# Mixture-of-experts blocks with stationary weights, transposed up products and a ring for chosen weights

## The edit

The hidden tile is made transposed: chunks of 128 columns of the up weights are stationary and the transposed block moves, so that the result has hidden channels on the partitions and can be the stationary side of the down product as it is. The transposes of the hidden tile and their copies go, and the pipeline has depth 3. In layer 1 the bias now lies along the partitions and is added inside the Gelu, one call for each chunk of 128. For the 15 register-chosen blocks of each layer the weights are no longer read from the resident copy with a register address; SyncE loads them from DRAM into a ring of four buffers.

```diff
-DEPTH = 4
+DEPTH = 3
+STAGED = 4
+STAGE_LAG = 5
+W0, W1 = 2 * M0 + M0, 2 * M1 + M1 // 128
...
+        w_all = [sb("w_one_sb", [P, E0, W0]), sb("w_two_sb", [P, E1, W1])]
+        staged = sb("staged", [P, STAGED, W1])
...
+        def weights_of(m, b):
+            return w_all[m][:, b, :] if b < EXP[m] else staged[:, (b - EXP[m]) % STAGED, :]
+
+        def weights_there(eng, m, b):
+            j = b - EXP[m]
+            if j >= 0:
+                eng.wait_ge(w_staged[m][j % STAGED], 16 * (j // STAGED + 1))
...
# SyncE
-            sp.dma_start(b1_sb[:], b1.partition_broadcast(P)).then_inc(w1_in, 16)
...
+                for i in range(NBLK[m] + STAGE_LAG):
+                    if i < NBLK[m]:
+                        b = i
...
+                        if b >= XSLOTS:
+                            sp.wait_ge(y_done[m], b - XSLOTS + 1)
...
+                        sp.dma_start(xblk[:, b % XSLOTS, :], src).then_inc(blk_in[m][b % XSLOTS], 16)
+                    if i - STAGE_LAG >= EXP[m]:
+                        b = i - STAGE_LAG
+                        j = b - EXP[m]
+                        load_values(mybir.EngineType.SP, m, b, blk_e, EXP[m] - 1, e_of_blk)
+                        if j >= STAGED:
+                            sp.wait_ge(down_mm[m], b - STAGED + 1)
+                        sp.dma_start(staged[:, j % STAGED, 0:WIDE[m]], (w_one, w_two)[m][:, bass.ds(e_of_blk.pop(b), 1), :]
+                                     ).then_inc(w_staged[m][j % STAGED], 16)
...
# ScalarE, layer 1 (in layer 0 only the copy of hidT goes)
-                    nc.scalar.activation(hid[:, b % 2, :], act_in[:, b % 2, :], ACT.Gelu).then_inc(act_done[1], 1)
...
-                    nc.scalar.copy(hidT[:, b % 2, :, :], bank[4 + b % 2][:]).then_inc(hidT_done[1], 1)
+                    for c in range(M1 // P):
+                        nc.scalar.activation(hid[:, b % 2, c * P:(c + 1) * P], bank[2 + b % 2][:, c * P:(c + 1) * P], ACT.Gelu,
+                                             bias=w[:, 2 * M1 + c:2 * M1 + c + 1]).then_inc(act_done[1], 1)
...
# VectorE, layer 1
-                    nc.vector.tensor_tensor(act_in[:, b % 2, :], bank[2 + b % 2][:], b1_sb[:, bass.ds(e, 1), :],
-                                            ALU.add).then_inc(biased[1], 1)
...
# TensorE
                     if 1 in parts:
                         b = i - 1
-                        mm(bank[2 + b % 2][:, 0:UP[m]], xblkT[:, b % 2, :], up[:, bass.ds(e, 1), :], start=True, stop=True).then_inc(up_mm[m], 1)
...
+                        w = weights_of(m, b)
+                        weights_there(pe, m, b)
...
+                        for c in range(ups):
+                            ins = mm(bank[2 + b % 2][:, c * P:(c + 1) * P], w[:, c * P:(c + 1) * P], xblkT[:, b % 2, :], start=True, stop=True)
+                        ins.then_inc(up_mm[m], 1)
...
                     if 3 in parts:
                         b = i - 3
-                        for c in range(HIDT[m]):
-                            ins = tr(bank[4 + b % 2][:, c * P:(c + 1) * P], hid[:, b % 2, c * P:(c + 1) * P], ident[:])
...
-                    if 4 in parts:
-                        b = i - 4
...
-                            ins = mm(bank[6 + b % 2][:, 0:C], hidT[:, b % 2, c, :], down[:, bass.ds(e_down, 1), c, :],
-                                     start=c == 0, stop=c == HIDT[m] - 1)
+                        for c in range(downs):
+                            if m == 1:
+                                pe.wait_ge(act_done[1], downs * b + c + 1)
+                            ins = mm(bank[4 + b % 2][:, 0:C], hid[:, b % 2, c * P:(c + 1) * P], w[:, (ups + c) * P:(ups + c + 1) * P],
+                                     start=c == 0, stop=c == downs - 1)
                         ins.then_inc(down_mm[m], 1)
```

More of the change, by code:

```diff
@@ L54, with program @@
 NCOL = _at
-def program(nc, x_tok, cols, rows, w01, wo, w12, b1, b2, out):
+def program(nc, x_tok, cols, rows, w_one, w_two, b2, out):
     fp32, bf16, i32, u32 = mybir.dt.float32, mybir.dt.bfloat16, mybir.dt.int32, mybir.dt.uint32
@@ L79, in program @@
         row_b = sb("row_b", [P, 2, C])
[L80 to L86, removed]
+        w_all = [sb("w_one_sb", [P, E0, W0]), sb("w_two_sb", [P, E1, W1])]
+        staged = sb("staged", [P, STAGED, W1])
+        zeros = staged[:].rearrange("p s m -> p (s m)")[:, 0:ZERO]
         b2_sb = sb("b2_sb", [P, E1, C])
@@ L165, in program @@
         hid = sb("hid", [P, 2, M1])
-        hidT = sb("hidT", [P, 2, M1 // P, P])
         ysum = sb("ysum", [P, 2, C])
@@ L213, in program @@
         blk_in = [sems(f"blk_in{m}_", XSLOTS) for m in range(2)]
-        x_tr, x_copy, up_mm, biased, act_done, hid_done, hid_tr, hidT_done, down_mm, y_done = [
+        w_staged = [sems(f"w_staged{m}_", STAGED) for m in range(2)]
+        x_tr, x_copy, up_mm, act_done, hid_done, down_mm, y_done = [
             [sem(f"{n}{m}") for m in range(2)] for n in
-            ("x_tr", "x_copy", "up_mm", "biased", "act_done", "hid_done", "hid_tr", "hidT_done", "down_mm", "y_done")]
+            ("x_tr", "x_copy", "up_mm", "act_done", "hid_done", "down_mm", "y_done")]
         y_out = [sems(f"y_out{m}_", YSLOTS) for m in range(2)]
@@ L221, in program @@
         x2_done, out_ready, out_done = sem("x2_done"), sem("out_ready"), sem("out_done")
-        NBLK, EXP, UP = (NB0, NB1), (E0, E1), (2 * M0, M1)
-        HIDT = (M0 // P, M1 // P)
+        NBLK, EXP, WIDE = (NB0, NB1), (E0, E1), (W0, W1)
         RT_BANK, RK_BANK = (6, 2), (7, 3)
@@ L265, in _ @@
             for e in range(0, E0, 4):
-                sp.dma_start(w01_sb[:, e:e + 4, :], w01[:, e:e + 4, :]).then_inc(w0_in, 16)
-            for e in range(0, E0, 8):
-                sp.dma_start(wo_sb[:, e:e + 8], wo[:, e:e + 8]).then_inc(w0_in, 16)
+                sp.dma_start(w_all[0][:, e:e + 4, :], w_one[:, e:e + 4, :]).then_inc(w0_in, 16)
             clear_slots(1)
             for e in range(0, E1, 2):
-                sp.dma_start(w12_sb[:, e:e + 2, :], w12[:, e:e + 2, :]).then_inc(w1_in, 16)
+                sp.dma_start(w_all[1][:, e:e + 2, :], w_two[:, e:e + 2, :]).then_inc(w1_in, 16)
@@ L272, in _ @@
             for m in range(2):
                 sp.wait_ge(cleared[m], 16 * (EXP[m] * REGION * ROW // P // ZERO))
-            sp.dma_start(b1_sb[:], b1.partition_broadcast(P)).then_inc(w1_in, 16)
             sp.dma_start(b2_sb[:], b2.partition_broadcast(P)).then_inc(w1_in, 16)
             for m in range(2):
-                row_of_blk = {}
+                row_of_blk, e_of_blk = {}, {}
                 sp.wait_ge(rows_out[m], 16 * NG)
[L279 to L286, removed]
+                for i in range(NBLK[m] + STAGE_LAG):
+                    if i < NBLK[m]:
+                        b = i
+                        if b == EXP[m]:
+                            sp.wait_ge(blk_done, m + 1)
+                        load_values(mybir.EngineType.SP, m, b, blk_row, EXP[m] * REGION - P, row_of_blk)
+                        if b >= XSLOTS:
+                            sp.wait_ge(y_done[m], b - XSLOTS + 1)
+                        src = slots[m][b * REGION:b * REGION + P, :] if b < EXP[m] else slots[m][bass.ds(row_of_blk.pop(b), P), :]
+                        sp.dma_start(xblk[:, b % XSLOTS, :], src).then_inc(blk_in[m][b % XSLOTS], 16)
[7 more added lines that the diff above has]
+                                     ).then_inc(w_staged[m][j % STAGED], 16)
@@ L481, in experts0 @@
                     nc.scalar.activation(act_in[:, b % 2, 0:M0], bank[2 + b % 2][:, 0:M0], ACT.Silu).then_inc(act_done[0], 1)
[L482 to L486, removed]
             steps(0, experts0)
@@ L514, in _ @@
             load_tables(GELU_SET)
+            act.wait_ge(w1_in, 5 * 16)
             def experts1(i, parts):
@@ L518, in experts1 @@
                     b = i - 2
-                    after(act, biased[1], b, 0)
-                    after(act, hid_tr[1], b, 2)
-                    nc.scalar.activation(hid[:, b % 2, :], act_in[:, b % 2, :], ACT.Gelu).then_inc(act_done[1], 1)
-                if 3 in parts:
-                    b = i - 3
-                    after(act, hid_tr[1], b, 0)
+                    w = weights_of(1, b)
+                    weights_there(act, 1, b)
+                    after(act, up_mm[1], b, 0)
                     after(act, down_mm[1], b, 2)
-                    nc.scalar.copy(hidT[:, b % 2, :, :], bank[4 + b % 2][:]).then_inc(hidT_done[1], 1)
+                    for c in range(M1 // P):
+                        nc.scalar.activation(hid[:, b % 2, c * P:(c + 1) * P], bank[2 + b % 2][:, c * P:(c + 1) * P], ACT.Gelu,
+                                             bias=w[:, 2 * M1 + c:2 * M1 + c + 1]).then_inc(act_done[1], 1)
             steps(1, experts1)
@@ L754, in experts0 @@
                     after(dve, act_done[0], b, 0)
-                    after(dve, hid_tr[0], b, 2)
+                    after(dve, down_mm[0], b, 2)
```

(71 more changed lines are left out.)

## What the kernel has to compute

```python
for e in range(16):                                   # layer 0
    h = silu(x @ w0[e]) * (x @ w1[e])
    out = out + dense_w[..., e:e + 1] * (h @ wo[e])
...
for e in range(8):                                    # layer 1
    hdn = gelu(flat @ W1[e] + b1[e])
    y = hdn @ W2[e] + b2[e]
    out = out + gates[:, e:e + 1] * y
```

## The kernel as it stood

| what | value |
|---|---|
| time, median of 3 | 270.7 us |
| profiled execution: own time / span | 271.1 / 269.4 us |
| TensorE busy / VectorE / ScalarE / GpSimd | 188.8 / 154.2 / 86.1 / 93.2 us |
| mean granted TensorE clock | 0.834 |
| highest rate of the DMA in 40 slices | 431 GB/s, 428 in the second |
| chain that ended last: TensorE's share | 56% |
| bias add of layer 1, 128x512 on VectorE | 684 ns |
| Gelu of 128x512 on ScalarE | 630 ns |

### Its profile

The page is one execution under the profiler, slowest core; times in us unless marked ns, Lnnn a source line. Parts: engine busy times, 40 slices in busy tenths (PEclk is TensorE's granted clock), DMA queues, the critical chain, the costliest instruction groups (busy, mean ns, idle before and its releaser), DMA issues.

```text
span 269.4 us, 3939 instructions
## 1 busy us (share of the span) xinstructions
PE 188.8 (70%) x1026; PEld 126.7 (47%) x1026; DVE 154.2 (57%) x609; ACT 86.1 (32%) x211; POOL 93.2 (35%) x126
## 2 busy tenths in 40 slices
PE   0785977757169999999309964555059999999800
PEld 0533444543026666666205843441026777777700
DVE  6449678568126666655248976664025666666414
ACT  2024666422004333444302143320004444443500
POOL 2650000657302555555600000077700444444420
PEclk9999999555759999999856995558658999999965
DMA  5999999999641323321150000011140222211015
GB/s 154 428 425 426 421 418 422 420 397 431 259 99 30 81 79 79 93 69 43 49 156 1 0 0 0 0 53 49 51 104 4 61 60 59 57 35 33 30 60 203
DMA packets 17621, 39.30 MB, mean 146 GB/s; under 512 B 2912, under 2 KB 13024, under 8 KB 14656
## 3 DMA queue, kind: packets, MB, share of 16 engines
q1 hardware_dynamic: 14848, 33.38, 33.7%
q0 software_dynamic: 2752, 5.67, 6.4%
HBM read 20.07 MB, written 18.97 MB: 145 GB/s over the span
## 4 chain that ended last, share of the span: by engine, by line
PE 56%; DVE 17%; DMA 9%; issue 6%; POOL 6%; ACT 2%; SPq 1%; DVEq 0%; POOLq 0%; ACTq 0%
PE bank L1008 19%; PE bank L1027 12%; PE bank L1020 6%; POOL slots L379 6%; PE bank L1049 3%; DMA slots<-rows_sb,pos 3%; DMA ysel<-answers 3%; PE bank L1002 2%; PE bank L925 2%; PE bank L916 2%; DMA answers<-yblk,answer_i 2%; DMA xblk<-slots 2%; DVE stats L547 2%; DVE mx L711 2%; PE bank L865 1%
## 5 line engine op out<-in xcount | busy, mean ns | idle before, releaser
L387 POOL DMA_INDIRECT answers<-yblk,answer_i x54 | 51.8, 959 | 76.0 <-DVE answer_i L745 68.4
L1008 PE MATMUL bank<-w_sb,xblkT 128*128 (+1 forms) x108 | 59.7, 637 | 0.4 <-DVE act_in L841 0.4
L379 POOL DMA_INDIRECT slots<-rows_sb,pos x32 | 31.0, 970 | 82.7 <-issue 41.4
L1020 PEld LDWEIGHTS bank<-ident,hid 128*128 128x128 f32 x154 | 20.0, 141 | 27.9 <-issue 24.3
L734 DVE COPY xblkT<-bank 128x128 f32<-128x128 f32 x54 | 15.3, 283 | 28.2 <-PE bank L1002 28.1
L1002 PE MATMUL bank<-ident,xblk 128*128 128x128 f32 x54 | 16.0, 295 | 20.7 <-DMA xblk<-slots 20.6
L521 ACT ACTIVATE hid<-act_in 128x512 f32<-128x512 f32 x23 | 14.5, 630 | 48.9 <-DVE act_in L841 48.9
L1020 PE MATMUL bank<-ident,hid 128*128 128x128 f32 x154 | 25.8, 273 | 0.8 <-ACT hid L521 0.8
L1027 PE MATMUL bank<-w_sb,hidT 128*128 (+1 forms) x184 | 24.2, 276 | 0.0
L865 PE MATMUL bank<-xnT,ident 128*128 128x512 f32 x20 | 15.0, 913 | 11.1 <-DVE xin L771 11.1
L1027 PEld LDWEIGHTS bank<-w_sb,hidT 128*128 128x128 f32 x184 | 22.3, 192 | 0.1
(11 more groups left out here) (172 smaller groups left out, 312.2 us busy)
## 6 DMA issues: line engine op xcount, KB each, us to landing
slots<-b_sb SPq DMA_DIRECT2D x12, 1040.0 KB, 16.4
w_sb<-w SPq DMA_DIRECT2D x8, 1024.0 KB, 25.9
xblk<-slots SPq DMA_DIRECT2D x54, 65.0 KB, 1.9
wo_sb<-wo SPq DMA_DIRECT2D x2, 1024.0 KB, 25.8
b_sb<-b SPq DMA_DIRECT2D x1, 2048.0 KB, 16.6
ysel<-answers SPq DMA_DIRECT2D x8, 256.0 KB, 3.5
answers<-yblk,answer_i POOLq DMA_INDIRECT x54, 2.2
col<-cols SPq DMA_DIRECT2D x1, 600.0 KB, 6.0
```

The costliest lines, as they stand in the source:

```text
L379: pool.indirect_dma_start(slots[m], bass.IndirectOffsetOnAxis(ap=pos[:, col_i:col_i + 1], axis=0), rows_sb[:, k, t, :], None).then_inc(row ...
L387: pool.indirect_dma_start(answers[m], bass.IndirectOffsetOnAxis(ap=answer_i[:, b:b + 1], axis=0), yblk[:, b % YSLOTS, :], None).then_inc(y ...
L1008: mm(bank[2 + b % 2][:, 0:UP[m]], xblkT[:, b % 2, :], up[:, bass.ds(e, 1), :], start=True, stop=True).then_inc(up_mm[m], 1)
L1020: ins = tr(bank[4 + b % 2][:, c * P:(c + 1) * P], hid[:, b % 2, c * P:(c + 1) * P], ident[:])
```

## Timing with the edit

Change in run time: +5.3%.

The changed kernel takes 285.25 us (median of 4 runs, 283.24 to 286.84) where the kernel before takes 270.42 us beside it: ratio 1.053, 95% interval 1.044 to 1.063. It is slower by some 15 us. The profiled execution took 283.24 us, its span is 281.5 us.

What follows compares the result with a forecast made beforehand. TensorE was taken to bound both expert stages, its steps following without a gap. From 270.7 us, - 16 (transposes) - 2 (fill and drain) - 1 (bias broadcast) + 15 (ring) = 266.7 us; predicted 267 us, range 259 to 276.

Steps and rivals of the forecast that it cites:

- Dropping the transposes and keeping the columns: Both expert stages on TensorE: steps fall to 1.43 and 1.89 us a block, 6.5 + 9.4 = 16 us gained.
- fill and drain: Expert stages: shorter pipeline fill and drain give 2 us.
- the missing bias broadcast: Ahead of the experts: the 2 MB bias broadcast disappears, which gives 1 us.
- the forecast's own terms: Layer 0 step on TensorE: 1.64 us, less 0.22 for transposes, up part 0.89 from 0.86; stated as 1.43 us.
- The ring is a closed loop: Last 15 blocks of each layer: two steps take up + down + load; 11 blocks of each cost 8 + 7 = 15 us.
- The load was put at 3.0 and 3.3 us with wake-up: Ring loads: 1.9 us landing, 0.8 and 1.1 for bytes, perhaps 0.3 SyncE; steps of 2.2 and 2.55 us.
- the one for the bytes: Ring loads: 393 and 526 KB at 428 GB/s add 0.8 and 1.1 us to a 65 KB load's 1.9 us.
- The first four of each ring nearly escape: First four ring blocks of each layer: almost no waiting, so only 11 blocks of each layer were charged.
- Slower through shared queues, or a lower clock in the stalls: Rival for the ring: queue sharing makes loads 4 us, or clock falls; end at 276 us; chance of slower 0.26.
- The case of loads of 4 us: Ring loads take 4 us; each microsecond of latency costs 22 blocks half of it, 11 us; end at 276 us.

## Looking back

### Why the prediction was wrong

The forecast was 267 us, in a range up to 276 us; 285.25 us were measured. The main cause of the outcome is that the weight loads of the ring of four buffers are sent too late: TensorE waits 24.6 us for them in the profile. With the ring left out, so that each register-chosen block multiplies by the resident weights of a fixed expert, the kernel takes 251.0 us; the ring costs 34 us where the transposed form gains 20. The 34 us are more than the waits, in part because a product that starts behind a wait is slower (1.00 us for 0.89) and because the granted clock was 0.62 for 4.5 us behind the first one.

**Dropping the transposes and keeping the columns gains 16 us, fill and drain 2, the missing bias broadcast 1: right in the sum.** Without the ring the time was 250.98 us, against 270.7 - 19 = 251.7. The steps are 1.45 and 1.90 us, forecast as 1.43 and 1.89; the forecast's own terms, 1.64 - 0.22 + 0.03, give 1.45, a slip of 0.6 us over layer 0. Layer 0's blocks were 6.2 us shorter than before and layer 1's 12.0, in the trace of a kernel that sends the ring's loads and reads none of them. The term for the broadcast looks too low: over the changed kernel and its six variants the first block starts at 71.9 to 74.7 us where it started at 76.1. No run took the broadcast away alone, so that this is not shown to be its work. Splitting the up product into chunks with a weight load each cost 0.03 us a step. The Trainium skill (TensorE: Matmul & The Clock Gate, the table at its top) says that TensorE's queue pulls weight loads ahead of matmuls in flight; by that rule the chunks should cost next to nothing, and the 0.89 us in place of 0.86 agree.

**The ring is a closed loop: a load goes out when the down product of four blocks before is done, so two steps last up + down + load: right in form.** It was tested from three sides. With half the bytes layer 0's loads landed in 2.4 us in place of 3.3, and a step fell from 2.55 to 2.1 us. With a fifth buffer three steps share one load: with the loads sent two blocks behind the block loads in place of five, the time was 278.4 us with four buffers and 262.1 us with five. With eight buffers the waits were gone at 252.0 us. With the landing time that each kernel measured, the loop gives the step of both layers to within 0.15 us for the rings of four and five.

**The load was put at 3.0 and 3.3 us with wake-up, and a step at 2.2 and 2.55 us: too small.** Issue to landing took 3.3 and 3.6 us, and 0.33 us passed between the end of the down product and the issue, 3.6 and 3.9 us together. The wake-up was sized right, at 0.3; the term that was too small is the one for the bytes, 0.8 and 1.1 us at 428 GB/s, a rate that the kernel before reached at its start, with many transfers of 1 MB under way. The ring's loads do not reach it: from 65 KB in 2.0 us to 384 KB in 3.3 us is 319 KB in 1.3 us, about 250 GB/s. Whether one load is slow by itself or by what moved beside it was not separated. A product that starts behind a wait is also slower (1.00 us for 0.89). With these numbers two steps in layer 0 are 1.45 + 0.33 + 3.3 = 5.1 us, 2.54 a step (2.55 measured), and in layer 1 1.89 + 0.33 + 3.6 = 5.8 us, 2.91 a step (2.91 measured, 2.97 with the last step). Over 11 blocks of each layer that is 12 + 11 = 23 us, not 15. The Trainium skill (DMA: Bandwidth & Descriptors, Anatomy of one DMA) puts one DMA of the GpSimd path at 2.0 us plus its bytes at 436 GB/s; that gives an estimate of 2.9 and 3.2 us for these loads, and the measurement, on the SyncE path, is 0.4 us above both.

**"The first four of each ring nearly escape": this step failed outright.** Their loads stand in SyncE's order behind the block load of five blocks ahead, which waits for a block buffer. The first was issued at 95.71 us, 1.4 us before TensorE wanted it, and cost a wait of 2.26 us; right behind it the granted clock was 0.62 in the mean of 4.5 us. Against the trace without the ring these blocks took 4.9 us longer in layer 0 and 4.4 us in layer 1, 9.3 us where the forecast had nothing. With the loads sent two blocks behind the block loads instead of five, layer 0's first four chosen blocks ran at 1.45 us and the kernel took 278.4 us, 7 us less than the changed kernel.

These two make up the 19 us by which the ring cost more than forecast (34 for 15), within 1 us: in the traces the eleven blocks behind the first four of each layer took 12.1 + 11.9 = 24.0 us longer than without the ring, 9 more than forecast, and the first four 9.3. The kernel without the ring ran once.

**Slower through shared queues, or a lower clock in the stalls: the side was named, the reason was not the main one.** With the same loads sent and nobody waiting for them the kernel took 249.4 us at a DMA share of 0.98. Behind the first four chosen blocks of layer 0 and in layer 1's ring the granted clock stayed at 1.00. The case of loads of 4 us, with an end at 276 us, was too mild: the loads took 3.6 and 3.9 us with wake-up and the kernel 285, since the case left out the first four blocks.

### What to carry to other kernels

A ring that is refilled when its consumer lets a buffer go has a loop: work from the wait to the release, wake-up of the issuing queue, issue to landing. Find how many steps that loop spans (the buffers, less the two steps for which the pipeline holds one between its up and its down product) and divide, before looking at bandwidth: here it was two steps with 4 buffers and three with 5, and with 8 the same bytes at almost full DMA share cost 1 us. Read what the first loads of a ring stand behind in their queue's program order, as the steady state does not tell it, and cost a single load by loads measured at two sizes, not by the rate that many loads reach together.

### What the runs showed of the hardware

- A load issued by SyncE, from issue to landing (medians): a block's 65 KB 2.0 us; ring loads sent once a step, beside block loads and scatters at a DMA share of 0.47 to 0.69, 192 KB 2.4, 257 KB 2.8, 384 KB 3.3, 514 KB 3.6. Sent ahead at a DMA share of 0.97 to 0.98, 384 KB took 4.8 to 5.0 us.
- At a DMA share of 0.97 and 334 GB/s TensorE kept a step of 1.45 us without a wait. The answer scatters took twice as long (4.4 us for 2.2), and TensorE did not wait.
- Behind a wait of 2.26 us the granted clock was 0.62 in the mean of the next 4.5 us, though the rest of layer 0's ring, with waits of 0.7 to 1.3 us in each step, ran at full clock. Behind single waits of 1.74 and 1.99 us, in the ring of 4 sent early, it stayed at 1.00 too.
